# A two-layer transformer kernel: attention value products in four column quarters of TensorE, values and sums of eight heads in one bank

## The chip, the core and the metric

The kernel runs on one core of a Trainium2 chip. A core has TensorE (matrix products into PSUM, 8 banks of 512 float32 columns by 128 partitions), VectorE, ScalarE, GpSimd, and SyncE, which issues most DMAs. Each engine runs its own instructions in order and waits on semaphores. The metric is the device time of one execution in microseconds; less is better.

## The reference

Two transformer layers on 4 sequences of 256 tokens, width 256. In each layer: layer norm with shift and scale, attention with 16 heads of 16 values each, a gated residual, another layer norm, a feed-forward part with experts, and a gated residual. In layer 0 four key/value heads serve 16 query heads, in layer 1 each head has its own. The attention of layer 0:

```python
logits = jnp.einsum('bhqd,bhkd->bhqk', q, k_ctx) / math.sqrt(dk)
mask = jnp.where(row[None, :] > row[:, None], -jnp.inf, 0.0).astype(x.dtype)
logits = logits + mask[None, None]
probs = jax.nn.softmax(logits, axis=-1)
out = jnp.einsum('bhqk,bhkd->bhqd', probs, v_ctx)
out = out.transpose(0, 2, 1, 3).reshape(Bx, Tx, D_MODEL)
return out @ c_w.T
```

Layer 1 does the same with its own rotation and weights. The softmax's division may come after the value product: out = (sum of exp(logit) v) / (sum of exp(logit)). Both kernels do it so.

## The kernel before

`plan()` writes one list of jobs, (kind, key, PSUM banks), by hand. Every engine walks the same list and does its share of each job. So program order is the same on all engines, and the order of this list is the schedule. A job on TensorE waits until the job that owned its banks before is done with them (`before[n]`); `after_pe` waits for TensorE's part of a job, `after` for the whole job.

`attention(L)` does 4 batches of 8 units; a unit is two heads. In step g it issues the score job T of unit g, then `beside(..., True)`, then the value job pv of unit g - 1, then `beside(..., False)`. `beside` has the preparation of the next batches: transposes of stacked query and key parts (`stq`, `stk`), products for the row maxima (`mx0`, `mx1`, whose maxima VectorE takes), the transposed maxima (`mT`), value and query projections (`v`, `qk`), the transpose of the normed input (`xT`), and in the last batch the router products (`rt`) of the feed-forward part. `op` is the output projection of the batch before, issued in unit 1.

- T (lines 1018 to 1043): scores transposed, keys in the partitions and queries in the columns, for two heads: mask, keys by queries, minus the row maximum. Even units use banks 0 and half of 1, odd units half of bank 1 and bank 2. For each head the first 128 keys meet 256 queries and the second 128 keys only the last 128.
- ScalarE's part of T (line 1299) takes the exponential of the 768 columns into `pr`, one of two buffers. It waits until the pv of two units before has read the buffer.
- pv (lines 1044 to 1058): for each head a 256-column and a 128-column float32 product. The weights `vpad` are 128 columns wide and nearly all zeros: for head j of four, columns 16j to 16j + 15 hold its values, and columns 64 + 16j to 64 + 16j + 15 hold ones. So the products of four heads (two units) add up in one bank: partitions 0 to 63 are the values of four heads, partitions 64 to 127 their sums, each repeated 16 times. Banks 3 and 4 alternate.
- VectorE's part of pv, once for four heads (lines 1586 to 1589): the reciprocal of the 64 partitions of sums, then the product with the 64 of values, into `aT`.
- `v` on ScalarE (line 1221, by `copy_out`): copies the projected values into `vpad`, one activation for each 128 tokens.
- GpSimd sets `vpad` to zero and writes its ones, at the start for both buffers, and again for one of them (`rezero`) ahead of layer 1, since layer 0's feed-forward part uses that memory.

Profile records: a float32 product appears as two loads of weights and two matmuls, a bfloat16 one as one of each.

## Time and profile before

| | |
|---|---|
| median of 3 runs | 718.03 us (717.36 to 720.73) |
| profiled execution | 717.06 us, of it the span of the core 715.3 us |
| granted TensorE clock, mean | 0.983 of full |
| TensorE matmul busy | 660.2 us, 92% |
| TensorE loading weights | 563.0 us, 79% |
| VectorE busy | 519.6 us, 73% |
| ScalarE busy | 349.0 us, 49% |
| GpSimd busy | 297.7 us, 42% |

The span is the time from the first to the last instruction; the execution has some 1.8 us around it. A TensorE record's duration includes the time until its results are out, so neighbouring records overlap, and what a product costs the engine is the distance of starts. The exponentials of the first attention stage begin at 40.0 us, its value products end about 154 us; the second stage runs from about 338 to 469 us. Between them is the feed-forward part of layer 0, behind them that of layer 1.

### The profile page before, as it was taken

The numbers are of one execution on the slowest core, as the hardware profiler recorded it, in microseconds if no ns is written. First come the engines' busy times: TensorE is split into PE (matmuls) and PEld (weight loads), VectorE is DVE, ScalarE is ACT, GpSimd is POOL, SyncE is SP. The second block draws the span as 40 slices with busy tenths as digits, with TensorE's granted clock in tenths as the row PEclk, the third lists the DMA queues.
The fourth block names the chain that finished last, engine by engine and source line by source line (L and its number), as shares of the span: only waits on it lengthen the run. The fifth ranks groups of instructions, "written<-read, shape, count | busy, mean of one in ns | idle before, by whom it ended". The sixth has DMA issues, their size and how long they took to land.

```text
span 715.3 us, 12644 instructions
## 1 busy us (share of the span) xinstructions
PE 660.2 (92%) x4496; PEld 563.0 (79%) x4496; DVE 519.6 (73%) x980; ACT 349.0 (49%) x597; POOL 297.7 (42%) x361
## 2 busy tenths in 40 slices
PE   7979999989999989999899999998997999999992
PEld 4468888877888767778778788876886999999982
DVE  4788796787665678568695967774795788888881
ACT  2343543354554453744627373435563566565660
POOL 6241220015444257243514341010365677777751
PEclk9989999999999999999999999999998999999997
DMA  8526000000000000000700000048665777777743
GB/s 289 155 85 284 2 1 1 1 1 1 1 1 1 0 1 1 1 1 0 258 25 16 1 16 1 16 147 350 214 222 199 228 194 206 204 203 194 192 98 82
DMA packets 22814, 69.63 MB, mean 97 GB/s; under 512 B 3918, under 2 KB 9438, under 8 KB 22226
## 3 DMA queue, kind: packets, MB, share of 16 engines
q0 software_dynamic: 9952, 31.92, 16.1%
q1 hardware_dynamic: 12802, 36.90, 14.8%
q8 instruction: 38, 0.62, 0.4%
q14 instruction: 22, 0.18, 0.1%
HBM read 52.02 MB, written 17.84 MB: 98 GB/s over the span
## 4 chain that ended last, share of the span: by engine, by line
PE 38%; DVE 15%; DMA 4%; issue 3%; ACT 2%; POOL 2%; SPq 0%; POOLq 0%; DVEq 0%; ACTq 0%
PE psum L1193 10%; PE psum L1091 4%; DVE gate_up L1795 3%; PE psum L1166 3%; PE psum L1054 3%; PE psum L1108 2%; DMA lora_rows_dram<-lora_rows_out 2%; PE psum L981 2%; DVE hidden_split L1811 2%; DVE lora_b_split L1772 1%; PE psum L990 1%; PE psum L1056 1%; PE psum L1042 1%; PE psum L1039 1%; PE psum L1009 1%
## 5 line engine op out<-in xcount | busy, mean ns | idle before, releaser
L1091 PE MATMUL psum<-hT_split,wgu_split 128*128 128x512 f32 x408 | 101.5, 398 | 1.6 <-issue 1.3
L1221 ACT ACTIVATE arena<-psum 96x1024 bf16<-96x1024 bf16 (+5 forms) x96 | 67.9, 738 | 50.9 <-PE psum L981 31.3
L1299 ACT ACTIVATE arena<-psum 128x768 f32<-128x768 f32 x64 | 51.8, 809 | 79.4 <-PE psum L1042 79.4
L1091 PEld LDWEIGHTS psum<-hT_split,wgu_split 128*128 128x128 f32 x408 | 74.8, 188 | 17.5 <-issue 2.4
L1924 POOL TENSOR_TENSOR wgu_split<-expert_weights,wgu_split 128x512 fp32r<-128x512 f32 (+1 forms) x34 | 43.7, 1288 | 89.9 <-ACT wgu_split L1335 89.9
L1054 PE MATMUL psum<-arena 128*128 128x256 f32 x256 | 79.6, 393 | 1.6 <-ACT arena L1299 1.6
L1193 PE MATMUL psum<-down_wide_high,hidden_split 128*128 128x320 f32 x322 | 74.8, 319 | 0.2 <-DVE hidden_split L1811 0.2
L1586 DVE RECIPROCAL arena<-psum 64x256 f32<-64x256 f32 x32 | 56.3, 1759 | 15.6 <-PE psum L1056 15.0
L1565 DVE TENSOR_REDUCE arena<-psum 128x2 f32<-128x512 f32 (+1 forms) x96 | 61.0, 680 | 4.2 <-PE psum L1009 3.6
L1108 PE MATMUL psum<-wd_split,hidden_split 128*128 128x256 f32 (+1 forms) x408 | 59.6, 296 | 1.0 <-DVE hidden_split L1685 1.0
L1108 PEld LDWEIGHTS psum<-wd_split,hidden_split 128*128 128x128 f32 (+1 forms) x408 | 53.1, 191 | 2.7 <-issue 2.0
L1895 POOL COPY arena<-arena 128x512 bf16<-128x512 bf16 x16 | 9.9, 616 | 108.1 <-DVE arena L1559 108.1
L1056 PEld LDWEIGHTS psum<-arena 128*128 128x128 f32 x256 | 49.2, 192 | 6.9
L1039 PE MATMUL psum<-arena 96*128 96x256 bf16 (+1 forms) x256 | 53.3, 246 | 0.0
L1042 PE MATMUL psum<-arena 66*128 66x256 bf16 (+1 forms) x256 | 53.3, 246 | 0.0
L1193 PEld LDWEIGHTS psum<-down_wide_high,hidden_split 128*128 128x128 f32 x322 | 52.2, 188 | 0.5 <-issue 0.5
L1193 PE MATMUL psum<-down_wide_low,hidden_split 128*128 128x320 f32 x161 | 49.7, 309 | 0.0
L1056 PE MATMUL psum<-arena 128*128 128x128 f32 x256 | 49.7, 276 | 0.0
L1166 PE MATMUL psum<-lora_b_split,lora_rows_split 128*128 x184 | 48.0, 385 | 1.1 <-DVE lora_rows_split L1784 1.1
L1685 DVE TENSOR_TENSOR hidden_split<-arena,hidden_split 128x512 fp32r<-128x512 f32 (+1 forms) x34 | 26.9, 790 | 27.3 <-ACT hidden_split L1356 27.3
L2001 POOL DMA_INDIRECT out_sums<-expert_out,block_target x23 | 38.4, 1670 | 16.6 <-DVE expert_out L1825 9.7
L1054 PEld LDWEIGHTS psum<-arena 128*128 128x128 f32 x256 | 39.6, 193 | 3.6 <-ACT arena L1299 2.0
(216 smaller groups left out, 1584.1 us busy)
## 6 DMA issues: line engine op xcount, KB each, us to landing
expert_weights<-in_wgu SPq DMA_DIRECT2D x1, 4224.0 KB, 13.1
lora_rows_dram<-lora_rows_out SPq DMA_DIRECT2D x8, 512.0 KB, 5.1
lora_b<-in_wb SPq DMA_DIRECT2D x8, 448.0 KB, 4.5
gate_rows_dram<-base_rows_out SPq DMA_DIRECT2D x8, 448.0 KB, 5.1
up_rows_dram<-base_rows_out SPq DMA_DIRECT2D x7, 448.0 KB, 3.3
expert_weights<-in_wmod SPq DMA_DIRECT2D x6, 512.0 KB, 7.2
expert_weights<-in_wd SPq DMA_DIRECT2D x1, 2176.0 KB, 19.2
expert_weights<-in_wbase SPq DMA_DIRECT2D x1, 1792.0 KB, 9.3
```

Source lines behind the costliest of these rows:

```text
L1039: mm(o, kT[0:NPART * HD, slot(L, b), h * NKV[L] // NH, kc * P:(kc + 1) * P], qT[0:NPART * HD, slot(L, b), h, S - nq:S], start=False, stop= ...
L1042: last = mm(o, small["msel"][:, h, :], mT[:, slot(L, b), S - nq:S], start=False, stop=i == 1, skip_group_check=True)
L1054: mm(pb[:, 0:S], vpad[:, slot(L, b), 0, h, :], pr[:, pu, at0 + i * S:at0 + (i + 1) * S], start=u % 2 == 0 and i == 0, stop=False)
L1056: last = mm(pb[:, P:S], vpad[:, slot(L, b), 1, h, :], pr[:, pu, at1 + i * P:at1 + (i + 1) * P], start=False, stop=u % 2 == 1 and i == 1)
L1091: last = mm(pb, wgs[:, n % 2, w, c, int(kind == "u"), :], hTs[:, d, c, :], start=t == 0, stop=t == len(terms) - 1)
L1108: last = mm(pt[:, banks[t // TB], t % TB * D:(t % TB + 1) * D], h0s[0:rows0(i), n % 2, d, t * P:(t + 1) * P], wd0s[0:rows0(i), n % 2, w, : ...
L1166: last = mm(pt[:, 2 * g + q, 0:IH1], xas[:, d, g, :], wbb[:, :, :, :].rearrange("p e g n -> p (e g n)")[:, bass.ds(expert[i % 4] * (2 * I1 ...
L1193: last = mm(pb[:, 0:D + R1], hks[:, d, c, :], down_wide[w][:, c, lo:lo + D + R1], start=c == 0 and n == 0, stop=c == IC1 - 1 and n == 2)
L1221: nc.scalar.activation(dst, src, ACT.Copy).then_inc(done[kind], 1)
L1299: nc.scalar.activation(pr[:, n % 2, :], src, ACT.Exp, scale=SCALE).then_inc(done[kind], 1)
L1565: vec.tensor_reduce(mx[:, slot(L, b), j, i * nh:(i + 1) * nh], pb.rearrange("p (h k) -> p h k", h=nh), AX, ALU.max).then_inc(done[kind], 1)
L1586: link(vec.reciprocal(rs[0:P // 2, :], pb[P // 2:P, 0:S]))
```

## The change

The weights of a value product become 32 columns wide, and four heads take the four quarters of TensorE's columns (output partitions 0 to 31, 32 to 63, 64 to 95, 96 to 127).

- A pv job is now four heads (two units), called q. It issues first the value products (part 0), then the same products with weights that are ones (`one_half`) for the sums (part 1). Within a part: the first 128 keys for the four heads, 256 columns each, then the second 128 keys, 128 columns each. Values go to columns 0 to 255 of the bank, sums to columns 256 to 511.
- In a quarter's 32 partitions the even q has the first 16 and the odd q the last 16, the other 16 columns of its weights being zeros. So two jobs, eight heads, add up in one bank: all 128 partitions hold values in the left half and the sums in the right half.
- VectorE takes one reciprocal of 128 x 256 and one product of 128 x 256 for eight heads.
- In `attention`, pv stands behind the T of an even unit and covers the two units before.
- The exponentials get four buffers in place of two, in memory that the smaller `vpad` leaves.
- The value copy of `v` becomes two activations, one for the first 16 and one for the last 16 columns of the quarters.
- GpSimd zeroes a quarter as much, and writes no ones into `vpad`.
- The rows of the output projection's weights are put in the new order of heads on the host.

```diff
@@ attention
-            if g:
-                b2, u2 = (g - 1) // units, (g - 1) % units
-                job("pv", L, b2, u2, banks=[3 + u2 // 2 % 2])
+            if g and u % 2 == 0:
+                b2, q2 = (g - 2) // units, (g - 2) % units // 2
+                job("pv", L, b2, q2, banks=[3 + q2 // 2])
@@ memory
-        vpad, at = carve(arena, 0, (2, TB, NH, P))
+        vpad = [carve(arena, q * TB * NH * P, (TB, NH, QW))[0] for q in range(2)]
+        late_pr, at = carve(arena, TB * NH * (P + QW), (2, 3 * S))
+        one_half, _ = carve(arena, at, (2, QW))
...
+        pr = [pr[:, 0, :], pr[:, 1, :], late_pr[:, 0, :], late_pr[:, 1, :]]
@@ TensorE
-                    L, b, u = key
-                    after(pe, "T", (L, b, u))
-                    if u == 0:
+                    L, b, q = key
+                    after(pe, "T", (L, b, 2 * q + 1))
+                    if q == 0:
                         after(pe, "v", (L, b, TB - 1))
+                        pe.wait_ge(v_half, TB * (L * B + b + 1))
                         pe.wait_ge(vpad_ready, min(b, 1) + 1 if L == 0 else 2 if b == 0 else 3)
-                    pu = unit(L, b, u) % 2
-                    at0, at1 = (0, 2 * S) if u % 2 == 0 else (S, 0)
-                    for i in range(2):
-                        h = 2 * u + i
-                        mm(pb[:, 0:S], vpad[:, slot(L, b), 0, h, :], pr[:, pu, at0 + i * S:at0 + (i + 1) * S],
-                           start=u % 2 == 0 and i == 0, stop=False)
-                        last = mm(pb[:, P:S], vpad[:, slot(L, b), 1, h, :],
-                                  pr[:, pu, at1 + i * P:at1 + (i + 1) * P],
-                                  start=False, stop=u % 2 == 1 and i == 1)
+                    for part in range(2):
+                        for kc in range(TB):
+                            nq = S - kc * P
+                            for j in range(4):
+                                n = unit(L, b, 2 * q + j // 2)
+                                at = (0, 2 * S) if n % 2 == 0 else (S, 0)
+                                at = at[kc] + j % 2 * nq
+                                rows = slice(QW * j, QW * j + QW)
+                                w = vpad[slot(L, b)][:, kc, 4 * q + j, :] if part == 0 else one_half[:, q % 2, :]
+                                last = mm(pb[rows, (part + 1) * S - nq:(part + 1) * S], w, pr[n % 4][:, at:at + nq],
+                                          start=q % 2 == 0 and part == 0 and kc == 0,
+                                          stop=q % 2 == 1 and part == 1 and kc == 1, skip_group_check=True)
@@ ScalarE: value copy
-                    copy_out(dst, src)
+                    for e in range(2):
+                        dst = bass.AP(v.tensor, v.offset + e * (4 * QW + HD), [v.ap[0], [8 * QW, NH // 8], [QW, 4], [1, HD]])
+                        ins = nc.scalar.activation(dst, src[:, e, :, :, :], ACT.Copy)
...
@@ ScalarE: exponentials
-                    if n >= 2:
-                        q = n - 2
-                        after_pe(act, "pv", (q // (NH // 2) // B, q // (NH // 2) % B, q % (NH // 2)))
+                    if n >= 4:
+                        q = n - 4
+                        after_pe(act, "pv", (q // (NH // 2) // B, q // (NH // 2) % B, q % (NH // 2) // 2))
@@ VectorE
-                    link(vec.reciprocal(rs[0:P // 2, :], pb[P // 2:P, 0:S]))
-                    lo = P // 2 * (g % 2)
-                    vec.tensor_tensor(aT[lo:lo + P // 2, slot(L, b), g // 2, :], pb[0:P // 2, 0:S],
-                                      rs[0:P // 2, :], ALU.mult).then_inc(done[kind], 1)
+                    link(vec.reciprocal(rs[:, :], pb[:, S:2 * S]))
+                    vec.tensor_tensor(aT[:, slot(L, b), g, :], pb[:, 0:S], rs[:, :], ALU.mult).then_inc(done[kind], 1)
```

The order on TensorE at the end of the first batch of layer 0, before. Line 1042 is the last product of unit 7's T, line 1017 the transposed maxima, lines 1054 and 1056 unit 7's predecessor's value products, line 1033 the mask of the next batch's first T.

```order
L1042 MATMUL psum<-arena 128x128
L1017 MATMUL psum<-c_identb,arena 66x128 x2
L1054 MATMUL psum<-arena 128x256
L1056 MATMUL psum<-arena 128x128
L1054 MATMUL psum<-arena 128x256
L1056 MATMUL psum<-arena 128x128
L1033 MATMUL psum<-arena,c_identb 128x2x128
L1039 MATMUL psum<-arena 128x256
```

The same place after the change. Line 1048 is the last product of unit 7's T, line 1023 the transposed maxima, line 1039 the mask of the next T, line 1045 its keys by queries.

```order
L1048 MATMUL psum<-arena 128x128
L1023 MATMUL psum<-c_identb,arena 66x128 x2
L1039 MATMUL psum<-arena,c_identb 128x2x128
L1045 MATMUL psum<-arena 128x256
```

Between an odd unit's T and the next even one's only the other work is left; two heads' value products (4 products) stood there before. Behind the even T, before the change (the first unit of the second batch; line 990 is a stack of transposes):

```order
L1042 MATMUL psum<-arena 128x128
L990 MATMUL psum<-c_identb,arena 96x128 x8
L1054 MATMUL psum<-arena 128x256
L1056 MATMUL psum<-arena 128x128
L1054 MATMUL psum<-arena 128x256
L1056 MATMUL psum<-arena 128x128
```

And after it, at the same place (line 996 is the stack, line 1066 the value products, all with 32 partitions of output):

```order
L1048 MATMUL psum<-arena 128x128
L996 MATMUL psum<-c_identb,arena 96x128 x8
L1066 MATMUL psum<-arena 32x256 x4
L1066 MATMUL psum<-arena 32x128 x4
L1066 MATMUL psum<-arena 32x256 x4
L1066 MATMUL psum<-arena 32x128 x4
```

4 full-width products for two heads have become 16 of 32 columns for four heads.

## Rows read from the trace of the kernel before

**Rows 1.** The page's busy table: engine, busy us, share, instructions.
```profile
PE 660.2 (92%) x4496; PEld 563.0 (79%) x4496; DVE 519.6 (73%) x980; ACT 349.0 (49%) x597; POOL 297.7 (42%) x361
```

**Rows 2.** Busy us in both attention stages: stretch, its length, engines, clock, DMA.
```profile
39.00:154.00 115.00, 109.37 (x915) 97.21 (x916) 92.77 (x197) 50.58 (x76) 21.42 (x47) 0.97 0.15 58
...
340.00:465.00 125.00, 119.29 (x1006) 103.45 (x1005) 92.77 (x189) 64.98 (x97) 39.21 (x56) 1.00 0.13 48
```

**Rows 3.** Who waited (us, times) for L1565 (maxima), then for L1299 (exponentials).
```profile
  PE psum L1004: 3.6, 7
  PE psum L971: 1.7, 1
...
  PE psum L1054: 1.6, 2
  PE psum L1033: 0.9, 1
```

**Rows 4.** Groups by line and shape: count, busy us, mean ns, idle before.
```profile
L1054 PE MATMUL psum<-arena 128*128 128x256 f32 x256 | 79.6, 393 | 1.6 <-ACT arena L1299 1.6
L1056 PE MATMUL psum<-arena 128*128 128x128 f32 x256 | 49.7, 276 | 0.0
L1586 DVE RECIPROCAL arena<-psum 64x256 f32<-64x256 f32 x32 | 56.3, 1759 | 15.6 <-PE psum L1056 15.0
L1588 DVE TENSOR_TENSOR arena<-psum,arena 64x256 f32<-64x256 f32 x32 | 13.3, 417 | 1.1
L1221 ACT ACTIVATE arena<-psum 128x256 f32<-128x256 f32 x16 | 5.8, 380 | 11.7 <-PE psum L981 11.6
```

**Rows 5.** Timeline, one pair of heads: start, length, engine, line, names, count.
```profile
142.16 0.42 PEld L971 LDWEIGHTS psum<-c_identf,xn 128*128 128x128 f32 x4
...
142.55 0.30 PEld L1054 LDWEIGHTS psum<-arena 128*128 128x128 f32 x2
142.66 0.60 PE L1054 MATMUL psum<-arena 128*128 128x256 f32 x2
...
143.09 0.39 PE L1056 MATMUL psum<-arena 128*128 128x128 f32 x2
...
143.86 0.10 PEld L1033 LDWEIGHTS psum<-arena,c_identb 128*128 128x128 bf16 x1
```

**Rows 6.** Timeline around products with four columns of weights (L955).
```profile
30.36 0.67 DVE L1565 TENSOR_REDUCE arena<-psum 128x4 f32<-128x512 f32 x1
...
30.87 0.38 PE L1009 MATMUL psum<-arena 96*128 96x256 bf16 x2
30.95 0.67 DVE L1504 COPY expert_weights<-psum 4x512 f32<-4x512 f32 x1
...
31.18 1.88 PE L955 MATMUL psum<-expert_weights,silu_cT 128*4 128x512 f32 x4
...
31.61 0.09 PEld L955 LDWEIGHTS psum<-expert_weights,silu_cT 128*4 128x4 f32 x1 [0.34 <-issue]
32.04 0.09 PEld L955 LDWEIGHTS psum<-expert_weights,silu_cT 128*4 128x4 f32 x1 [0.34 <-issue]
32.99 0.10 PEld L1004 LDWEIGHTS psum<-arena,c_identb 128*128 128x128 bf16 x1 [0.86 <-issue]
```

**Rows 7.** Timeline around a product with 64 columns of weights (L1098).
```profile
333.35 0.40 PE L1098 MATMUL psum<-w_partsT,arena 66*64 66x512 bf16 x1
...
333.68 0.30 PEld L1108 LDWEIGHTS psum<-wd_split,hidden_split 128*128 128x128 f32 x2 [0.23 <-issue]
```

**Rows 8.** Timeline, first two T jobs: T's end, exponentials, next T.
```profile
39.78 0.22 PE L1042 MATMUL psum<-arena 66*128 66x128 bf16 x1
...
40.04 0.81 ACT L1299 ACTIVATE arena<-psum 128x768 f32<-128x768 f32 x1
...
40.90 0.28 PE L1033 MATMUL psum<-arena,c_identb 128*128 128x256 bf16 x1 [0.90 <-ACT arena L1299]
```

**Rows 9.** Timeline, transposed maxima (L1017) and a router product (L1075).
```profile
70.52 0.28 PE L1017 MATMUL psum<-c_identb,arena 128*66 128x128 bf16 x2
...
144.81 0.97 PEld L1075 LDWEIGHTS psum<-c_wr,hT 128*128 128x128 f32 x8
```

More of the change, by code:

```diff
@@ L42 @@
 TB = S // P
+QW = 32
 DC = D // P
@@ L1061, in _ @@
                     need(pe, f"wo{L}")
-                    after(pe, "pv", (L, b, NH // 4 - 1))
+                    after(pe, "pv", (L, b, NH // 8 - 1))
                     for j in range(TB):
@@ L1576, in _ @@
                 elif kind == "pv":
-                    L, b, u = key
-                    if u % 2 == 0:
+                    L, b, q = key
+                    if q % 2 == 0:
                         continue
-                    g = u // 2
+                    g = q // 2
                     after_pe(dve, kind, key)
@@ L1861, in zero, with zero_values @@
             def zero(q, r, heads):
-                gp.memset(vpad[:, q, r, heads, :], 0.0).then_inc(zeroed, 1)
+                gp.memset(vpad[q][:, r, heads, :], 0.0).then_inc(zeroed, 1)
                 nzero[0] += 1
-            def ones(q):
+            def zero_values(q):
+                zero(q, 0, slice(0, NH))
                 pool.wait_ge(zeroed, nzero[0])
-                for r in range(TB):
-                    v = vpad[:, q, r, :, :]
-                    o = bass.AP(v.tensor, v.offset + P // 2, [v.ap[0], [4 * P, NH // 4], [P + HD, 4], [1, HD]])
-                    ins = gp.memset(o, 1.0)
-                ins.then_inc(vpad_ready, 1)
-            gp.memset(mwide[:, :, :], 0.0).then_inc(rows_zeroed, 1)
-            for r in range(TB):
-                zero(0, r, slice(0, NH))
+                gp.memset(vpad[q][:, 1, :, :], 0.0).then_inc(vpad_ready, 1)
+            gp.memset(mwide[:, :, :], 0.0).then_inc(rows_zeroed, 1)
+            gp.memset(one_half[:, :, :], 0.0).then_inc(zeroed, 1)
+            nzero[0] += 1
+            pool.wait_ge(zeroed, nzero[0])
+            for e in range(2):
+                gp.memset(one_half[:, e, HD * e:HD * (e + 1)], 1.0).then_inc(zeroed, 1)
+                nzero[0] += 1
+            zero_values(0)
             inverse_std(0)
             pool.wait_ge(xn_ready, 1)
-            ones(0)
-            for r in range(TB):
-                for h in range(0, NH, NH // 2):
-                    zero(1, r, slice(h, h + NH // 2))
-            ones(1)
+            zero_values(1)
             gp.memset(cpw[:, :, :, :], 0.0).then_inc(rows_zeroed, 1)
@@ L1906, in _ @@
                     after_pe(pool, "dn0", (1, HC0 - 1))
-                    for r in range(TB):
-                        zero(0, r, slice(0, NH))
-                    ones(0)
+                    zero_values(0)
                 elif kind == "st" and key[0]:
@@ L2072, in layouts, with quarters @@
     o["wqkv0"] = kmajor(np.concatenate([halves(a["L0_attn_q_w"]), halves(kv[:half]), kv[half:]], 0).T)
-    o["wo0"] = kmajor(a["L0_attn_c_w"].T)
+    def quarters(w):
+        return w.reshape(NH // 8, 2, 4, HD, D).transpose(0, 2, 1, 3, 4).reshape(-1, D)
+    o["wo0"] = kmajor(quarters(a["L0_attn_c_w"].T))
     o["wqkv1"] = kmajor(np.concatenate([a["L1_attn_Wq"], a["L1_attn_Wk"], a["L1_attn_Wv"]], 0).T)
-    o["wo1"] = kmajor(a["L1_attn_Wo"].T)
+    o["wo1"] = kmajor(quarters(a["L1_attn_Wo"].T))
     o["wr0"] = kmajor(np.concatenate([a["L0_ffn_router_weight"], a["L0_ffn_shared_gate_w"]], 0).T)
```

24 lines of the change are left out of this document (14 added, 10 removed).

## The prediction

> **What bounds the kernel now.** I began with the page's busy table: TensorE is busy 660.2 of 715.3 us, the other engines 49 to 73% [rows 1]. The changed instructions live in the two attention stages, so I cut the span there: in 39 to 154 us TensorE is busy 109.4 of 115 us and VectorE 92.8; in 340 to 465 us it is 119.3 and 92.8 of 125 [rows 2]. TensorE is the bound and has some 11 us of holes in both stages together. Who waited for the lines in question says who ends them: TensorE waited 3.6 + 1.7 us for VectorE's row maxima (a part of it ahead of the first stage) and 1.6 + 0.9 us for the exponentials [rows 3]. So what TensorE's own work costs is what the time costs, and VectorE's saving is worth only what it takes out of those waits.
>
> **The value products, before.** The groups by line give 128 products of 256 columns and 128 of 128 columns, each as two records [rows 4]. Their mean durations (393 and 276 ns) overlap, so I take the distance of starts. In the timeline of one pair of heads [rows 5] the weights of the first product start at 142.55 us and the next job's at 143.86: 1.31 us for two heads, 2.62 us for four. A 256-column product runs from 142.66 to 143.09, two passes of 0.215 us; a 128-column one takes the rest of a head, 1.31 / 2 - 0.43 = 0.22, two passes of about 0.11 us. There are 32 sets of four heads: 83.8 us.
>
> **The value products, after.** Four heads now take 16 products with 32 columns of weights: 8 of 256 and 8 of 128 columns, since values and sums are separate products. That is twice as many streamed columns. Whether it costs less depends on how far the four quarters run side by side, which no row of before shows. The bounds:
> - Serial: 8 x 0.43 + 8 x 0.22 = 5.20 us.
> - All four quarters together: a quarter of it, 1.30 us.
>
> I take a value between, for a reason in the rows. Each of these float32 products is two passes, one behind the other [rows 5]. Both passes of a head go to the same quarter, so the second can't start before the first is through: the four-column products, in one quarter all the time, stand 0.43 us apart, a full 512-column pass each [rows 6]. And TensorE's matmuls are in order in every row that I read. Then the second pass of head 0 starts at one pass time, head 1's first pass starts beside it, head 1's second pass waits for that, and so on: each head moves the whole on by one pass. At most two quarters run together, and a set costs 8 x 0.215 + 8 x 0.11 = 2.60 us, plus the last second pass, 0.11: as much as before. The gain of two and the doubled work cancel.
>
> The Trainium skill ("TensorE: Matmul & The Clock Gate", Part 3, What overlaps and what doesn't) says that matmuls start and end in strict program order with no reordering; rows 5 and 6 agree, in full-width products and in one quarter. By that rule the sum stays at 2.60 us; by the packing rule of the same page it would be the first rival below.
>
> **Going in and out of the narrow form.** The four-column products show it [rows 6]. The last 256-column product before them starts at 30.98 (30.87 and one step of 0.11) and is streamed at 31.09; they start at 31.18, 0.09 late. Behind them four passes of 0.43 end at 32.89 and the next weights start only at 32.99, 0.10 late, where otherwise weights are loaded under the running product. A 64-column product does the same: it starts at 333.35, streams 0.21 us, and the next weights start at 333.68, 0.12 late [rows 7]. So 0.2 us a set.
>
> The Trainium skill ("TensorEngine Tiling (Array Packing)", Key Properties) says a change of tiling mode drains TensorE; the 0.10 us of rows 6 is what this trace shows of it.
>
> Weights: in each step one head's first pass needs weights in another quarter. With four columns they take next to nothing; a load of 128 columns stands 0.11 us ahead of its product [rows 5], so 32 columns at most 0.03 us. If that shows in all 16 steps it is 0.5 us a set, if hidden nothing; four columns being the nearer form I allow 0.06. A set: 2.60 + 0.11 + 0.20 + 0.06 = 2.97 us against 2.62, **+0.35 x 32 = +11.2 us**.
>
> **The order of the work.** Score jobs (T) alternate between banks 0, 1 and banks 1, 2, so each waits for the exponentials of the one before. Before, two heads' products (1.31 us) stood between any two of them. Now four heads' products stand behind the even one, and nothing of theirs between an odd T and the next even one. What that leaves bare is in the trace's only such place [rows 8]: T's last product starts at 39.78 (through at 39.84), the exponentials run 40.04 to 40.85, the next T starts at 40.90: 1.06 us. The other work beside is the cover:
> - Unit 7 to the next batch: only the transposed maxima, 0.11 us [rows 9], 5 times (in layer 1's first batch value projections stand there too): 5 x 0.95 = 4.8 us.
> - The last batch of each layer: unit 3 has an x transpose (0.39 us, 142.16 to 142.55 by its weights [rows 5]), unit 5 a router product (0.97 us of weights [rows 9]): 2 x 0.67 + 2 x 0.09 = 1.5 us.
>
> In the remaining odd units maxima products, stacks or projections cover it. Together 6.3 us, and with some tenths where cover is thin **+6.5 us**. Later products can't slip in front of a waiting one, so I bound it by 3 and 9 us.
>
> **VectorE.** 16 reciprocals and 16 multiplies fewer: 16 x (1.759 + 0.417) = 34.8 us less work [rows 4]. They now have 128 partitions; a copy of 512 elements in 4 partitions takes 0.67 us and a maximum over 512 elements in 128 partitions 0.67 too [rows 6], so I cost them unchanged. TensorE's waits for VectorE were 5.3 us [rows 3]. But the maxima now come in a burst of six within two Ts (6 x 0.67 = 4.0 us of VectorE, three banks), with a reciprocal in front of it in unit 4. I take **-3 us**; bounds -6 (exponential waits too) and +4.
>
> **The rest at nothing.** The value copy is two activations for one, 16 times: the whole takes 0.38 us [rows 4], two halves at most twice that, 6 us more on ScalarE, which is half idle beside TensorE; without cover, +6. Zeroing is a quarter as long on GpSimd, 42% busy [rows 1]: 0, at most -1. Four buffers of exponentials take away a wait that no row shows. The weight layout is made on the host.
>
> **Sum.** 11.2 + 6.5 - 3 = +14.7 us on the profiled execution's 717.06 us (715.3 span and 1.8 around it): 731.8. The median of the runs shown is 718.03, 1.0 above; I say **731 us**. Its own range: low, neither weights nor switches show (2.71 a set: +3), holes 3, VectorE -6: 717, and 716 to allow for zeroing; high, 3.4 a set (+25), holes 7, others +3: 752.
>
> **Rivals.**
> 1. *All four quarters run together.* By the Trainium skill ("TensorE: Matmul & The Clock Gate", Measured speedup vs the span model) three column quarters gave 2.38 times, starts some 4 ns apart. As a mechanism of this kernel: if a second pass waits in its own quarter without holding up the next head, a set costs 1.30 + 0.11 + 0.20 = 1.61 us, 1.01 less: -32.3 us, holes +6.5, VectorE 0 (in the first stage it has 92.8 - 17.4 = 75 us of work against TensorE's 109.4 - 16 = 93, still not the bound): 717.06 - 25.8 = 691 us, 684 to 700. For it: heads stand innermost in the new loops. Against it: the passes of one product are neighbours [rows 5]. Chance 0.36.
> 2. *Nothing overlaps.* If float32 in quarters runs one after the other, as the four-column rows do (one quarter there, so they can't tell), a set costs 5.20 + 0.20, +2.78 x 32 = +89 us: about 808 us. It decides as soon as two different quarters don't stream together. Chance 0.13.
> 3. *Between:* three quarters together or holes filled, a set near 2.1 us: -17 + 7 - 3, 704 us (698 to 717). Chance 0.08.
>
> **How the numbers follow.** The forecast 0.43, the rivals 0.36, 0.13 and 0.08. A measurement of this kernel tells 0.5%, 3.6 us, from no change. Faster: 0.36 + 0.05 = 0.41. Same: 0.03 of rival 3, 0.04 of the forecast's low end = 0.07. Slower: 0.39 + 0.13 = 0.52. The range must reach to rival 1: 686 to 752 leaves out rival 2 and the lower ends of rival 1. The likeliest case alone is 716 to 752, on the slow side.
>
> **What would show it.** The distance from the first value product of a set to the next job's weights: 2.9 us is the forecast, 1.6 rival 1, 5.4 rival 2. Starts in the new line: a head's first pass beside the former head's second pass (forecast), four starts within some ns of one another (rival 1), or 0.2 us between all (rival 2). The 0.1 us at either end of a set. Waits of TensorE's score product (the mask's) for the exponentials near 6 us in place of 0.9. VectorE busy near 485 us. I am wrong if sets are near 1.6 us, or if the holes between an odd and an even T are absent.

## The result, and the profile after

| | before | after |
|---|---|---|
| median | 718.03 us (716.98 to 720.73) | 708.80 us (706.62 to 714.25) |
| ratio after to before | | 0.9886, 95% interval 0.9861 to 0.9912 |
| profiled execution, its span | 717.06, 715.3 us | 714.25, 712.4 us |
| granted clock, mean | 0.983 | 0.959 (0.963 to 0.970 in the other four runs) |

The kernel became 1.1% faster, some 9 us. The forecast was 731 us, 13 us slower. The profiled execution of after is the slowest of its five, so times are taken from the medians below, and its trace shows what happens where; sums of waits read from it are those of that execution.

The busy table of the page, and busy us of the two attention stages (columns as in [rows 2]):

```profile
PE 641.2 (90%) x5008; PEld 519.7 (73%) x5008; DVE 486.2 (68%) x948; ACT 350.5 (49%) x613; POOL 288.2 (40%) x356
```
```profile
39.00:154.00 115.00, 98.86 (x1155) 75.31 (x1154) 77.48 (x185) 51.15 (x80) 20.89 (x47) 0.91 0.15 59
340.00:465.00 125.00, 109.40 (x1262) 82.42 (x1264) 80.65 (x178) 66.04 (x104) 36.09 (x54) 0.95 0.14 48
```

Against [rows 1] and [rows 2], TensorE has lost 19 us of busy time and is no longer busy for 95% of the stages but for 86 and 88%. VectorE has lost 33.4 us. The clock has fallen from 0.97 and 1.00 to 0.91 and 0.95.

The groups that answer to [rows 4], by line and shape:

```profile
L1066 PE MATMUL psum<-arena 128*32 128x256 f32 x512 | 44.0, 419 | 2.7 <-ACT arena L1313 2.7
...
L1600 DVE RECIPROCAL arena<-psum 128x256 f32<-128x256 f32 x16 | 28.1, 1754 | 23.3 <-PE psum L1066 23.3
...
L1066 PE MATMUL psum<-arena 128*32 128x128 f32 x512 | 27.4, 288 | 0.0
```

The mean of a matmul record has hardly moved (393 to 419, 276 to 288 ns), while 1024 records stand where 512 stood and their busy time fell from 129.3 to 71.4 us: records now lie over one another. What a set of four heads costs is in the timeline (start, length, engine, line, names, count):

```profile
75.59 1.24 PEld L1066 LDWEIGHTS psum<-arena 128*32 128x32 f32 x32
...
77.03 0.50 PEld L996 LDWEIGHTS psum<-c_identb,arena 128*96 128x96 bf16 x8 [0.20 <-issue]
```

From the first weights to the next job's weights it is 1.44 us. Ahead of the set there is 0.09 us more: in the set at 59.69 the second of the two products below starts at 59.38 + 0.11 = 59.49 and is streamed by 59.60. So a set takes 1.53 us where it took 2.62. The starts inside it come from narrow windows on that set: of the two single rows below, the first shows what runs at 59.73, the second what runs at 59.95.

```profile
59.38 0.38 PE L1015 MATMUL psum<-arena 96*128 96x256 bf16 x2
59.69 1.51 PE L1066 MATMUL psum<-arena 128*32 128x256 f32 x32
```
```profile
59.69 0.42 PE L1066 MATMUL psum<-arena 128*32 128x256 f32 x4
```
```profile
59.69 0.64 PE L1066 MATMUL psum<-arena 128*32 128x256 f32 x8
```

Four passes have started 0.04 us into the set, one for each quarter. A pass of 256 columns lasts 0.40 us in such a row by itself and the four together 0.42, so they start some 7 ns apart. The four second passes (0.38 us each) are in by 59.95, with ends at 59.69 + 0.64: they start from 59.93, 0.24 us behind the first. All four quarters run together.

32 sets at 1.09 us less are 35 us of TensorE's work. Only 9 us arrived. Who TensorE waited for, against [rows 3] (the line that waited, then the line it waited for; us in total, times, longest):

```profile
PE psum L1010 <- DVE arena L1579: 13.2, 10, 1.8
PE psum L1039 <- ACT arena L1231: 5.7, 5, 1.1
...
PE psum L1075 <- DVE arena L1601: 2.8, 2, 1.4
PE psum L1066 <- ACT arena L1313: 2.7, 2, 1.6
...
PE psum L1039 <- ACT arena L1313: 2.0, 3, 0.9
```

L1010 is the mask of the maxima products and L1579 VectorE's maxima: 3.6 us have become 13.2. L1039 is the mask of T; the trace names the copy of the transposed maxima (L1231) and the exponentials (L1313), together 7.7 us. L1075 is the output projection.

One of the waits for VectorE, first on TensorE, then what VectorE did in that time:

```profile
63.40 0.38 PE L1015 MATMUL psum<-arena 96*128 96x256 bf16 x2
65.62 0.28 PE L1010 MATMUL psum<-arena,c_identb 128*128 128x256 bf16 x1 [1.84 <-DVE arena L1579]
```
```profile
60.97 1.88 DVE L1579 TENSOR_REDUCE arena<-psum 128x4 f32<-128x512 f32 x3
62.77 1.75 DVE L1600 RECIPROCAL arena<-psum 128x256 f32<-128x256 f32 x1
64.55 0.42 DVE L1601 TENSOR_TENSOR arena<-psum,arena 128x256 f32<-128x256 f32 x1
64.89 1.88 DVE L1579 TENSOR_REDUCE arena<-psum 128x2 f32<-128x512 f32 x3
```

VectorE works without a break from 60.97 to 66.77. The reciprocal of eight heads and its product, 2.2 us, stand between two threes of maxima, and the maxima's banks come free only behind them. But they stood at this place before the change too:

```profile
60.42 1.88 DVE L1565 TENSOR_REDUCE arena<-psum 128x4 f32<-128x512 f32 x3
...
62.33 1.76 DVE L1586 RECIPROCAL arena<-psum 64x256 f32<-64x256 f32 x1
...
63.56 0.59 PE L1054 MATMUL psum<-arena 128*128 128x256 f32 x2
...
64.57 3.81 DVE L1565 TENSOR_REDUCE arena<-psum 128x2 f32<-128x512 f32 x6
...
65.32 0.28 PE L1004 MATMUL psum<-arena,c_identb 128*128 128x256 bf16 x1 [0.28 <-DVE arena L1565]
```

VectorE made TensorE wait 0.28 us there, because TensorE had 1.31 us of value products to do between the two maxima products. After the change none stand there. So the longer wait is cover that is gone, more than new work of VectorE at a bad place.

The clock behind that gap (stretch, length, busy us of PE, PEld, DVE, ACT, POOL, clock, DMA):

```profile
53.00:60.00 7.00, 7.00 (x85) 5.42 (x81) 3.00 (x7) 4.38 (x7) 0.00 (x0) 1.00 0.97 420
...
66.70:70.00 3.30, 3.30 (x32) 2.10 (x34) 2.47 (x7) 0.81 (x1) 0.00 (x0) 0.52 0.05 21
70.00:90.00 20.00, 18.86 (x233) 15.00 (x226) 11.40 (x28) 11.49 (x20) 4.10 (x10) 1.00 0.01 2
```

The granted clock goes from 2.4 to 1.2 GHz for some 3.3 us, about 1 us behind the end of the gap; it does so again at 97 us, behind the next gap of this kind:

```profile
96.76 0.28 PE L1010 MATMUL psum<-arena,c_identb 128*128 128x256 bf16 x1 [1.85 <-DVE arena L1579]
```
```profile
97.00:101.00 4.00, 4.00 (x35) 2.69 (x36) 2.87 (x6) 0.81 (x1) 0.00 (x0) 0.57 0.00 0
```

In the kernel before the longest wait of a maxima product is 0.8 us, and from 60 to 100 us its clock is 1.00. Not every such wait has a fall behind it: in the second stage of after TensorE waits 1.67 us at 364 us and 1.85 us at 368 us, and the clock stays at 2.4 GHz until 401 us.

### The profile page after: what moved, and what is told of

Same layout as the page of the kernel before. It is cut to its first block, busy times and chain, and to the rows that moved or that the text cites. A ratio compares the mean times of both kernels' runs of the same rounds, so it can differ in the third digit from the quotient of the medians.

```text
span 712.4 us, 13612 instructions
## 1 busy us (share of the span) xinstructions
PE 641.2 (90%) x5008; PEld 519.7 (73%) x5008; DVE 486.2 (68%) x948; ACT 350.5 (49%) x613; POOL 288.2 (40%) x356
## 4 chain that ended last, share of the span: by engine, by line
PE 35%; DVE 16%; DMA 5%; issue 4%; ACT 4%; POOL 1%; SPq 0%; POOLq 0%; DVEq 0%; ACTq 0%
PE psum L1203 10%; PE psum L1101 4%; DVE gate_up L1807 3%; PE psum L1176 3%; PE psum L1066 3%; DMA lora_rows_dram<-lora_rows_out 3%; PE psum L987 2%; PE psum L1118 2%; DVE hidden_split L1823 1%; DVE lora_b_split L1784 1%; PE psum L996 1%; DVE arena L1600 1%; ACT arena L1231 1%; PE psum L1075 1%; PE psum L1208 1%
## 5 line engine op out<-in xcount | busy, mean ns | idle before, releaser
L1101 PE MATMUL psum<-hT_split,wgu_split 128*128 128x512 f32 x408 | 104.4, 407 | 1.6 <-issue 1.3
L1101 PEld LDWEIGHTS psum<-hT_split,wgu_split 128*128 128x128 f32 x408 | 77.1, 194 | 18.2 <-issue 2.4
L1313 ACT ACTIVATE arena<-psum 128x768 f32<-128x768 f32 x64 | 51.8, 809 | 77.2 <-PE psum L1048 76.9
L1231 ACT ACTIVATE arena<-psum 96x1024 bf16<-96x1024 bf16 (+4 forms) x80 | 62.6, 810 | 41.5 <-PE psum L987 24.5
L1579 DVE TENSOR_REDUCE arena<-psum 128x2 f32<-128x512 f32 (+1 forms) x96 | 60.9, 680 | 22.4 <-PE psum L1015 22.2
L1066 PE MATMUL psum<-arena 128*32 128x256 f32 (+1 forms) x1024 | 53.4, 354 | 2.7 <-ACT arena L1313 2.7
L1045 PE MATMUL psum<-arena 96*128 96x256 bf16 (+1 forms) x256 | 55.5, 254 | 0.0
L1048 PE MATMUL psum<-arena 66*128 66x256 bf16 (+1 forms) x256 | 55.4, 254 | 0.0
L1066 PEld LDWEIGHTS psum<-arena 128*32 128x32 f32 x1024 | 30.8, 117 | 21.8 <-issue 7.6
L1010 PE MATMUL psum<-arena,c_identb 128*128 128x256 bf16 (+1 forms) x96 | 31.5, 328 | 14.3 <-DVE arena L1579 13.2
L1600 DVE RECIPROCAL arena<-psum 128x256 f32<-128x256 f32 x16 | 28.1, 1754 | 23.3 <-PE psum L1066 23.3
L1039 PE MATMUL psum<-arena,c_identb 128*128 128x256 bf16 x128 | 36.2, 283 | 8.2 <-ACT arena L1231 5.7
```

The source lines that it names most:

```text
L1045: mm(o, kT[0:NPART * HD, slot(L, b), h * NKV[L] // NH, kc * P:(kc + 1) * P], qT[0:NPART * HD, slot(L, b), h, S - nq:S], start=False, stop= ...
L1048: last = mm(o, small["msel"][:, h, :], mT[:, slot(L, b), S - nq:S], start=False, stop=i == 1, skip_group_check=True)
L1066: last = mm(pb[rows, (part + 1) * S - nq:(part + 1) * S], w, pr[n % 4][:, at:at + nq], start=q % 2 == 0 and part == 0 and kc == 0, stop=q ...
L1101: last = mm(pb, wgs[:, n % 2, w, c, int(kind == "u"), :], hTs[:, d, c, :], start=t == 0, stop=t == len(terms) - 1)
L1231: nc.scalar.activation(dst, src, ACT.Copy).then_inc(done[kind], 1)
L1313: nc.scalar.activation(pr[n % 4], src, ACT.Exp, scale=SCALE).then_inc(done[kind], 1)
```

## The experiments

The theory after these readings: (1) the four quarters run together because a pass that can't start waits in its own quarter and doesn't hold up the others; (2) the new order of the work and VectorE's bursts, which the narrower products uncover, take back most of the gain. The rivals are that the quarters overlap for another reason (the order of the loops), that VectorE matters little, and that the half clock is the loss. Each kernel is set against the kernel before on the same chip: its median was 717.7 us for runs 1 to 4, 716.0 for 5 to 8 and 717.6 for 9 and 10. After stands 9.2 us under its own (718.03), and where a run is said to be so much under or over after, it is the difference of these distances.

**1. Heads outermost (e_serial).**

```diff
-for part in range(2):
-    for kc in range(TB):
-        nq = S - kc * P
-        for j in range(4):
+for j in range(4):
+    for part in range(2):
+        for kc in range(TB):
+            nq = S - kc * P
```

> The changed kernel with the heads as the outermost loop of a value job, so that a head's eight passes follow each other in one quarter. Theory P (quarters run side by side when neighbouring products go to different quarters): a set of four heads takes about 5.2 us in place of 1.5, and the kernel 708.8 + 32 x 3.7 = 827 us less the some 23 us of TensorE's new waits and 5 to 10 us of clock that this hides: 795 to 815 us. Rival Q (the engine finds work for idle quarters whatever the order): the set stays at 1.5 us and the time at 709.

Measured: 758.39 us, ratio 1.0566 (1.0540 to 1.0591). Slower, but not as slow as serial work. The set in the timeline, and what runs at 76.35 and at 76.58:

```profile
75.89 3.53 PE L1066 MATMUL psum<-arena 128*32 128x256 f32 x32
...
79.34 0.28 PEld L996 LDWEIGHTS psum<-c_identb,arena 128*96 128x96 bf16 x4 [0.20 <-issue]
```
```profile
76.13 0.49 PE L1066 MATMUL psum<-arena 128*32 128x256 f32 x2
```
```profile
76.34 0.63 PE L1066 MATMUL psum<-arena 128*32 128x128 f32 x4
```

A set is 3.45 us, not 5.2. Head 0's passes start at 75.89, 76.13, 76.34, 76.45 and 76.56; the fourth of the four records is the first pass of head 1 at 76.57, beside head 0's fifth pass, when three of head 0's eight are still to come. So head 1 was let go before head 0 was through, and while more than three passes stood behind the running one in one quarter, everything behind them stood too. Four in a row (run 2) and eight (this run) were tried, nothing between. Neither of the two expectations had this.

**2. Heads outermost, sums left out (e_oldcost).** Half of the products; the reciprocal takes the values' half of the bank.

```diff
+for j in range(4):
+    for part in range(1):
+        for kc in range(TB):
...
-link(vec.reciprocal(rs[:, :], pb[:, S:2 * S]))
+link(vec.reciprocal(rs[:, :], pb[:, 0:S]))
```

> The changed kernel with heads outermost and the sums left out (the reciprocal reads the values): the new order of work and the new VectorE work, but TensorE's value products cost about what they did before, 2.6 to 2.8 us a set. It tells the order's price apart. Theory A (where the gain went: TensorE's 35 us came off, and 23 us came back as waits that the order and VectorE set): with 1.2 us x 32 = 38 us of work put back, the waits behind the value products shrink, and the time is 718 to 728 us, with the granted clock back near 0.98. Rival B (the order itself costs little and only the clock took the gain): below 718.

Measured: 700.85 us (699.42 to 702.45), ratio 0.9768 (0.9741 to 0.9794). As a kernel with the old cost it failed: a set takes 0.8 us, so its time, though below 718, says nothing between the two expectations. What it shows instead is the plainest row of the study, what runs at 57.135 and the whole set:

```profile
57.09 0.44 PE L1066 MATMUL psum<-arena 128*32 128x256 f32 x4
```
```profile
57.09 0.88 PE L1066 MATMUL psum<-arena 128*32 128x256 f32 x16
```

Each head has four passes here, and in program order head 0's four come before head 1's first. Yet all four heads' first passes start within 0.04 us of each other, before head 0's second, which starts 0.24 us after its first. With one running and three waiting in each quarter nothing is held up. It also says how much TensorE's work is still worth: with the 0.09 us of going in a set is 0.9 us, 0.63 less than after, and these 20 us in all brought 7.6 us.

**3. Values and sums behind different Ts (e_split).** The value products of four heads stand behind the even T, their sums behind the next odd T, so a piece of 0.8 us stands between any two Ts. The output projection moves to unit 2, and the value projections one unit later.

```diff
-            if b > 0 and (u, first) == (0, False):
+            if b > 0 and (u, first) == (1, False):
                 values(L, b + 1)
...
-            if g and u % 2 == 0:
+            if g > 1:
...
-                job("pv", L, b2, q2, banks=[3 + q2 // 2])
+                job(("pw", "pv")[u % 2], L, b2, q2, banks=[3 + q2 // 2])
...
-                if u == 1 and b > 0:
+                if u == 2 and b > 0:
...
-                    for part in range(2):
+                    for part in (int(kind == "pv"),):
```

> The changed kernel with a value job cut in two: the value products of four heads stay behind the even unit's scores, the products for the sums go behind the odd unit's, and output projection and value projections of a batch move one unit later. The same products, in another order. Theory A: the 1.31 us holes between an odd unit's scores and the next even one's shrink by 0.65 us each (7 of them: -5 us), and shorter holes keep the clock (-5 us): 697 to 703 us. Rival C (only VectorE's maxima matter): within 3 us of 708.8.

Measured: 702.04 us (701.72 to 702.50), ratio 0.9783 (0.9764 to 0.9801). The same work, 6.4 us less than after. TensorE's waits for the same partners:

```profile
PE psum L1068 <- ACT arena L1315: 8.1, 2, 4.3
...
PE psum L1012 <- DVE arena L1581: 3.4, 4, 1.4
...
PE psum L1041 <- ACT arena L1315: 1.7, 5, 0.9
```

The maxima's wait is 3.4 us for 13.2, with the reciprocal still between the maxima on VectorE (at 62.32 us, where TensorE has a piece of products to do and doesn't wait). T's mask (L1041) waits 2.6 us in all for 7.7, though the transposed maxima now wait 3.4 us that they didn't before. The largest wait sits at the end of the two stages, where the last exponentials come late (L1068 is the value product there, 4.3 us once). As one run moved three kinds of jobs, it doesn't say what each is worth.

**4. The reciprocal in two halves (e_recip2).** Puts the 34.8 us of VectorE's work back that the change takes away, at the new place.

```diff
-link(vec.reciprocal(rs[:, :], pb[:, S:2 * S]))
-vec.tensor_tensor(aT[:, slot(L, b), g, :], pb[:, 0:S], rs[:, :], ALU.mult).then_inc(done[kind], 1)
+for lo in (0, P // 2):
+    half = slice(lo, lo + P // 2)
+    link(vec.reciprocal(rs[half, :], pb[half, S:2 * S]))
+    ins = vec.tensor_tensor(aT[half, slot(L, b), g, :], pb[half, 0:S], rs[half, :], ALU.mult)
+ins.then_inc(done[kind], 1)
```

> The changed kernel with reciprocal and multiply done in two halves of 64 partitions, which gives VectorE back the 34.8 us of work that the change took off. Theory V (VectorE is the bound in units 3 to 6 of a batch, where maxima, rotation and a reciprocal meet): six such places pay the whole 2.2 us, and the output projections behind unit 0 some of it: +13 to +25 us, 722 to 734. Rival W (VectorE's work is hidden beside TensorE): within 3 us of 708.8.

Measured: 758.67 us (752.91 to 759.08), ratio 1.0543 (1.0497 to 1.0589): 50 us slower than after, for 34.8 us of VectorE. Theory V had the way right and the size far too small (722 to 734).

```profile
PE psum L1010 <- DVE arena L1579: 27.1, 10, 4.2
PE psum L1075 <- DVE arena L1603: 13.5, 8, 3.6
```

The longest wait for the maxima has grown from 1.8 to 4.2 us, by one reciprocal and its product, the output projection waits with it, and the clock is down to 0.934. VectorE's chain is a bound of the new order. Without the one reciprocal for eight heads the change would have been slower than before.

**5. The old cost in the new order (e_onequarter).** All value products in the first quarter, no sums; a product of ones opens the bank. Left out: the sums and the heads' own places; the reciprocal takes the values' half, as in run 2.

```diff
+if q % 2 == 0:
...
+    mm(pb[:, :], one_col.broadcast_to((P, P)), one_col.broadcast_to((P, 2 * S)), start=True, stop=False, skip_group_check=True)
+for j in range(4):
+    for part in range(1):
...
-                rows = slice(QW * j, QW * j + QW)
+                rows = slice(0, QW)
```

> The changed kernel with the value products of all four heads sent to the first quarter of columns and the sums left out (values and sums are not those of the reference; a 0.2 us product of ones fills the bank once for eight heads). Nothing can run side by side, so TensorE's value products cost 2.6 to 2.8 us a set, what they did before, under the new order and with the new VectorE work. Theory A: the price of the order shows alone, since VectorE's waits are partly covered again: sets +1.2 us x 32 and 3.4 us for the ones, less some 15 us of waits and 8 us of clock: 722 to 732 us, 5 to 14 us above before. Rival B (order and VectorE's waits cost nothing by themselves, only the clock took the gain): 712 to 718 us, since VectorE has 35 us less to do.

Measured: 746.14 us (742.88 to 748.51), ratio 1.0423 (1.0375 to 1.0470), against 716.02 us of the kernel before on this chip: +30.1 us, outside both expectations. A set, from its first weights to the next job's:

```profile
59.63 2.52 PEld L1070 LDWEIGHTS psum<-arena 128*32 128x32 f32 x16 [0.21 <-issue]
...
62.35 0.10 PEld L1010 LDWEIGHTS psum<-arena,c_identb 128*128 128x128 bf16 x1 [0.20 <-issue]
```

2.72 us, and 0.09 ahead of it: 2.81 against 2.62 before, 32 x 0.19 = 6.1 us; the 16 products of ones some 0.2 us each, 3.2. What is left of the 30.1, **21 us, is the new order at the old price of the products**, and with it whatever else the change brought, VectorE's smaller work among it. TensorE's waits in this run:

```profile
PE psum L1010 <- DVE arena L1583: 8.6, 8, 1.8
PE psum L1039 <- ACT arena L1235: 5.7, 5, 1.1
```

With 2.0 us more for exponentials, T's mask waits 7.7 us for 0.9 in the kernel before, and the maxima products 8.6 for 3.6: 12 of the 21 us. The mean clock of this kernel's runs is 0.970, of the kernel before on this chip 0.981; 1.1% of 742 us, 8 us, is an upper bound of what the half clock adds.

And from this kernel to after, the sets fall by 32 x 1.28 + 3.2 = 44 us, and the time (each against its own chip's before) by 30.1 + 9.2 = 39: there the narrow products pay nearly in full.

**6 and 7. Half of the maxima's work, in after (e_light_after) and in before (e_light_before).** The maximum over every second key; the sum and the products are the same, and a maximum serves only to shift the exponent. It takes 24 us from VectorE in either kernel (busy 486.2 to 462.2 us, 519.6 to 495.3).

```diff
-vec.tensor_reduce(mx[...], pb.rearrange("p (h k) -> p h k", h=nh), AX, ALU.max)
+vec.tensor_reduce(mx[...], pb.rearrange("p (h k) -> p h k", h=nh)[:, :, ::2], AX, ALU.max)
```

> The changed kernel with the row maxima taken over every second key only (the maxima are not those of the reference; the softmax does not depend on which bound is taken off). 96 reductions read 256 columns in place of 512: about 0.27 us each or 26 us less work on VectorE, at the place where TensorE waits for it. Theory V: the 14.9 us of waits ahead of maxima products go, and the clock comes back with them: 685 to 695 us. Rival W: the waits turn into others, 703 us or more.

> The same edit in the kernel before (row maxima over every second key). There TensorE waited only 5 us for VectorE's maxima: 26 us less work on VectorE takes off at most that, 713 to 717 us. If it gained more than 8 us, VectorE was a bound in the kernel before too, and my reading of its TensorE as the bound was wrong.

Measured: after 700.19 us (698.85 to 704.22), ratio 0.9792 (0.9748 to 0.9835), so 6.6 us under after; before 712.58 us (710.07 to 714.32), ratio 0.9936 (0.9914 to 0.9959), 3.4 us under before. By the medians the same saving on VectorE is worth twice as much after the change, but by the ratios' intervals it is 3 to 10 us there and 3 to 6 before, so the difference isn't shown. The first came out between its two expectations (685 to 695, and 703 or more), and TensorE still waits 8.8 us for the maxima; the second 0.4 us below its own.

**8. An order that failed (e_best1).** The split, with the norm, its transpose and the first queries earlier and the second router product later. The edit moves the norm by half a unit and the other two by one and a half.

```diff
-            if (u, first) == (1, True):
+            if (u, first) == (0, False):
...
-            if (u, first) == (2, False):
+            if (u, first) == (1, True):
...
-            if (u, first) in ((3, True), (6, False)):
+            if (u, first) in ((1, False), (6, False)):
...
-                if u == 5 + b2:
+                if u == 5 + 2 * b2:
```

> The split order of e_split, with two moves more: the layer norm, transpose and first query projection of the batch after next come two units earlier, so that the first rotation on VectorE no longer meets the maxima; and the second router product of each layer's last batch comes one unit later, behind the last exponentials. Theory A: e_split's waits for maxima at 3.2 us go, its 4.4 and 4.0 us waits for the last exponentials shrink to 1 us, against 702.0 us of e_split: 692 to 697 us. Rival: the earlier rotation delays the first maxima or the output projection by as much: 702 us.

Measured: 711.75 us (707.80 to 713.91), ratio 0.9937 (0.9919 to 0.9956), 11 us slower than the split, and worse than both expectations.

```profile
PE psum L979 <- DVE xn L1543: 14.7, 5, 6.0
PE psum L1093 <- DVE w_parts L1510: 5.4, 1, 5.4
```

The transpose now comes half a unit behind the norm, before VectorE has normed its rows. Jobs stand in one list for all engines; moved ahead for TensorE, they move into VectorE's burst.

**9. The gaps filled (e_fill).** Products that nobody reads, in the two kinds of gap, to see whether the half clock is what costs.

```diff
+                    if step == 9:
+                        job("fill", L, b, u, 14, banks=[4])
...
+            if u == 0 and 0 < b < B:
+                job("fill", L, b, u, 8, banks=[3])
```

> Adds to the changed kernel products whose results nobody reads: 8 bf16 products of 128x256 ahead of the first T of unit 0 of batches 1 and later, and 14 ahead of the maxima products of step 9 in unit 5, in the two places where TensorE stands still for 1.3 to 2.0 us (exponentials of the last unit, VectorE's maxima). They compute nothing new and wait for nothing new. Theory A, that the half-clock stretches of the changed kernel (20.5 us and 13.7 us of them in the two attention stages of its profiled execution, up to some 17 us of time) come behind these two gaps: the half-clock time in the two attention stages falls to under 12 us in all and the time to 698 to 705 us, from 708.8. Rival B, that the granted clock falls for another reason, or that it costs little because TensorE would otherwise wait for VectorE and ScalarE: the half-clock time stays over 20 us, and the time is 707 to 715 us, as the added products take 2 to 4 us where the gaps were shorter than they are.

Measured: 708.12 us (705.99 to 711.02), ratio 0.9863 (0.9812 to 0.9915): after's 0.9886 again, within the intervals. The middle of the first stage, of before, after and this kernel in turn:

```profile
55.00:140.00 85.00, 83.86 (x705) 74.42 (x705) 68.33 (x126) 34.15 (x51) 12.55 (x32) 1.00 0.13 55
```
```profile
55.00:140.00 85.00, 74.49 (x900) 56.64 (x898) 56.24 (x114) 35.32 (x57) 11.82 (x30) 0.96 0.14 59
```
```profile
55.00:140.00 85.00, 80.56 (x998) 62.93 (x999) 56.45 (x114) 36.86 (x60) 12.86 (x32) 1.00 0.12 49
```

The clock is back at 1.00 in this stretch: there the fall was a consequence of the gaps. Over the two attention stages the clock is 0.94 and 0.97 for 0.91 and 0.95, some 20 us at half clock in place of 34, where theory A had under 12 and rival B over 20. And the time has not moved: it is in B's range. So filling gaps brings back a part of the clock, and nothing of the time shows. VectorE gets through the same work in the stretch above, 56.5 us for 56.2 in after. 132 added products at 0.11 us are 14.5 us in place of waits; I can't tell from this run whether they cost what the clock gave back or whether neither was on the path. The equal busy time suggests that the pace is VectorE's; this run doesn't show it, but runs 4, 6 and 10 change VectorE's work alone or with the split, and the time goes with it.

**10. Split and half the maxima together (e_split_light).** The diffs of 3 and 6.

> The kernel of the split (value products behind even T, sums products behind odd T, measured 702.0 us) with the maxima of the scores taken over every second key, which takes some 13 us from VectorE's work; the result is unchanged, since the maximum only shifts the exponent. The two edits by themselves gave -6.7 us (split) and -8.6 us (half the maxima) against the changed kernel's 708.8. Theory A, that they remove different waits (the split the wait of T and of the op for exponentials and reciprocals, the lighter maxima the wait of the maxima products for VectorE): the sum of both, 691 to 696 us. Rival B, that both shorten the same chain through VectorE: no more than the better one, 699 to 703 us.

Measured: 695.82 us (695.71 to 696.51), ratio 0.9694 (0.9656 to 0.9732). The two gains over after, 6.4 and 6.6 us, give 12.5 together: they add up within the noise, as theory A had it. This is the fastest version, 22 us under before. Waits and the stages:

```profile
PE psum L1068 <- ACT arena L1315: 8.1, 2, 4.3
...
PE psum L1012 <- DVE arena L1581: 2.3, 2, 1.2
```
```profile
39.00:154.00 115.00, 106.32 (x1210) 79.13 (x1211) 75.82 (x197) 55.51 (x89) 25.11 (x51) 0.94 0.15 59
340.00:465.00 125.00, 115.74 (x1227) 86.23 (x1226) 72.35 (x190) 60.37 (x100) 32.07 (x46) 0.99 0.16 56
```
```profile
139.90 0.21 ACT L1323 ACTIVATE sig<-diff 128x6 f32<-128x6 f32 x1 [4.94 <-DVE diff L1642]
...
140.54 0.79 ACT L1315 ACTIVATE arena<-psum 128x768 f32<-128x768 f32 x1
```

TensorE is back at some 92.5% of both stages. Its largest wait there, 8.1 us in two, is for the last exponentials. The list has put router work of the feed-forward part ahead of them, and ScalarE stands 4.94 us for VectorE's part of it (`diff`) before it comes to them; the one order tried against it was run 8.

## Why the prediction was wrong

The order of the rows below is that of the prediction's sum.

The step that failed is the first term, the cost of a set of value products. The order's term was mis-sized too, the other way, so that the time came out nearer to the forecast than the mechanism deserved. 708.8 us lies below the forecast's own 716 to 752 and above rival 1's 684 to 700. It lies within rival 3's 698 to 717, which had sets near 2.1 us: that is chance.

- **The value products: the step that failed.** The sum said that the second pass "can't start before the first is through" and, since matmuls are in order, "At most two quarters run together": 2.60 us a set. The first half is right: in after the second passes start 0.24 us behind the first, in every quarter. The second half is wrong. A pass that can't start yet waits in its quarter, and the passes behind it for other quarters go on. Runs 1 and 2 show both the freedom and its limit: three passes waiting in one quarter hold nobody up; with more than three waiting, everything behind them stood (run 1). The rows that the argument leaned on [rows 5, 6] have full-width products or one quarter only; there nothing could overtake, so their order said nothing on quarters. The set is 1.53 us, 0.08 under rival 1's 1.61.
- **The order that this step took from a page.** The Trainium skill ("TensorE: Matmul & The Clock Gate", Part 3, What overlaps and what doesn't) says that matmuls start and end in strict program order. The traces of after and of run 2 disagree across quarters, and the measurement decides. The packing rule of the same page, cited with rival 1, was the one to go by: it has starts some 4 ns apart, and here they are 7.
- **Going in and out.** 0.2 us a set were priced for both, and 0.06 for weights; measured are 0.09 in and 0.09 out of the 1.53, and no weights that show. Right in size. "TensorEngine Tiling (Array Packing)" (Key Properties) in the Trainium skill has the drain at a change of mode; the 0.09 agrees.
- **The order of the work, +6.5 us, "bound by 3 and 9".** Mis-sized. The holes between an odd and an even T are where it put them, and as large: five waits, 5.7 us in total, for the copy of the transposed maxima, which ScalarE makes behind the exponentials, and 2.0 us for exponentials, 7.7 against "near 6". But run 5 puts the whole order at 21 us. What was left out is that the value products covered other waits too. In run 5 the maxima products wait 8.6 us for 3.6, since between two of them TensorE has nothing of its own to do while VectorE takes a reciprocal. The waits of T's mask and of the maxima products make up 12 of the 21 us; at most some 8 are the clock. Among the rest may be a wait for GpSimd's stacks at the start of the second stage: 1.84 us at 348 us in after, at a place where value products stood before the change and the wait was 0.40.
- **VectorE, -3 us.** The size of the work was right: busy 486.2 us against "near 485", and a reciprocal on 128 partitions takes 1754 ns where 64 took 1759. The worth was not. VectorE has less to do, but with less work of TensorE's beside its bursts it is the bound for part of each batch: waits for the maxima went from 3.6 to 13.2 us, and 34.8 us more of its work cost 50 us (run 4). Rival 1 had the same fault. It compared totals, "75 us of work against TensorE's 109.4 - 16 = 93, still not the bound", where it is decided by what TensorE has to do beside each burst. Its 691 lacks the 14 us by which the order cost more than 6.5, and the 5 us of the sum below.
- **The rest at nothing.** ScalarE's busy time rose by 1.5 us with the two activations for one, GpSimd's fell by 9.5; the one new wait for GpSimd, 1.84 us, is told above with the order. No run took these apart.

In one sum, from the runs: -35 us for the sets and +21 for the order at the old cost give -14. The measured -9 leaves 5 us for what the shorter products uncover: the same numbers as in run 5, where the step to after fell short of its 44 by 5. The lines of this sum differ in chip and are good to 2 us or so.

How much of the order's 21 us is the half clock stays open. The mean clock of after's runs, 0.963 against 0.983, is 2% of 707 us, 14 us of full-speed time less, an upper bound of its cost in after; for run 5 alone the bound was 8. Run 9 took part of it away and gained nothing measurable. A kernel of before's order with the new products wasn't tried, so 21 us is taken at the old cost of a set alone.

## What to carry to other kernels

Narrow products in different column quarters run side by side even when each is a float32 product of two passes, if the quarter is the innermost loop. Four passes in a row for one quarter cost nothing either (run 2), eight did (run 1); the numbers between weren't run. When the bounding engine loses a seventh of its work in a stage, read the second engine's work in time and not in sum: the change that took two fifths off TensorE's sets was worth 1.1% alone, 2.2% with its pieces spread between the waits, and 3.1% with VectorE's burst lightened. Don't join small pieces that cover waits into a large one: a long operation in another engine's burst, the reciprocal here, cost 0.28 us of waiting with such a piece beside it and 1.84 without. Whether it would pay to move the reciprocal out of the burst wasn't tried.

## What the runs showed of the hardware

- Across column quarters TensorE's passes do not keep program order. With three passes waiting behind the running one in each quarter, the four quarters' first passes start 7 to 13 ns apart (runs 2 and after); with seven behind, the next quarter starts only when three are left, 0.68 us after the first (run 1).
- The reciprocal of 256 columns takes 1.75 us on 64 partitions and on 128 alike, four times the product beside it (0.42 us).
- In the first stage of after the clock fell to 1.2 GHz behind waits of 1.84 and 1.85 us of a TensorE that was otherwise busy; with products in the gaps (run 9) it stayed at 2.4 GHz through the same stretch. In the second stage waits of 1.67 and 1.85 us had no fall behind them for 30 us, so the length of one wait doesn't tell.
